# Two triangle layers, a global layer and a convolution: last weights moved, the first layer's scale on VectorE, inverse root by Ln and Exp

## Chip, cores and metric

The kernel runs on one core of one Trainium2 chip. The metric is the time of one execution on the device in microseconds, the median of the runs shown. TensorE (PE, with PEld for its weight loads), VectorE (DVE), ScalarE (ACT), GpSimd (POOL) and SyncE (SP, which issues the DMAs) work in parallel, each in the order of its own program, and wait for one another through semaphores.

## The reference, cut to what matters

The input x is (2, 64, 64, 256) in float32. Four layers follow one another: a triangle attention layer (L0), a global attention layer (L1), a second triangle layer (L2), and a depthwise 3x3 convolution with its centre tap masked, plus its own input (L3).

```
def _L0_conv_ref(x_in, Wq, Wk, Wv1, Wv2, Wo, ln_agg_g, ln_agg_b, W1, b1, W2, b2, ln_out_g, ln_out_b):   # L2 is the same
    q, k, v1, v2 = (x_in @ W).reshape(B, N, N, H, d_k) for each of Wq, Wk, Wv1, Wv2
    scores = jnp.einsum('bilhd,bljhd->biljh', q, k) / np.sqrt(d_k)
    att = jax.nn.softmax(scores, axis=2)
    out = jnp.einsum('biljh,bilhd,bljhd->bijhd', att, v1, v2)
    h = x_in + out.reshape(B, N, N, E) @ Wo
    h = _layer_norm(h, ln_agg_g, ln_agg_b)
    mlp = jax.nn.relu(h @ W1 + b1) @ W2 + b2
    return _layer_norm(mlp + h, ln_out_g, ln_out_b)

def _layer_norm(x, g, b):
    return (x - m) * jax.lax.rsqrt(v + EPS) * g + b

def _L3_conv_ref(x, kernel):
    out = depthwise 3x3 convolution of x with kernel, centre tap masked, padding 'SAME'
    return out + x
```

with N = 64, E = 256, H = 8, d_k = 32, F = 512. The convolution pads with zeros.

## The kernel before, in words

`conv_seq_kernel` calls `triangle_layer` ("tri0"), `global_layer`, `triangle_layer` ("tri2") and `conv_layer`; each stores its output to DRAM and the next loads it.

A triangle layer goes over the two batches (`nc.Fori(0, B)`), and each pass has two stages. Stage 1 (lines 267 to 453) makes scores, their maxima and v2 for the whole batch, in 16 groups of rows. Stage 2, the **pair stage**, takes 32 pairs of rows; a pair is 128 tokens. Everything the prediction speaks of in the two triangle layers is in the pair stage.

Per pair, the sum over l of att, v1 and v2 is made in 16 **units** of 16 channels each. For a unit, VectorE (line 763) or GpSimd (line 844) multiplies v2 (in SBUF) by the probabilities into a product buffer, and TensorE multiplies that by v1 laid out on block diagonals (line 587, 32 matmul records a unit). The string `UNITS = "DDDPDPDPDPDDPDPD"` says who makes which: ten of VectorE (D0 to D9) and six of GpSimd (P0 to P5). VectorE reads the probabilities from PSUM, GpSimd from SBUF. Each engine has two product buffers, so D2 waits until TensorE is done with D0's, P2 until it is done with P0's, and so on (`product_free`). TensorE takes the units in the order of the string; D0 and D1 come first, then the output projection of the pair before, then D2, P0, D3, P1, and so on to P5 and D9, the last.

The rest of the work of a pair is spread over later steps. In step n of `body(n, prep, units, dense, last, i)`, the units are those of pair n; `prep` prepares the probabilities of pair n + 1 (the exponentials, line 689; the normalization, lines 787 and 790; the transposes, 639; the copies, 714 and 715); `dense` handles pair n - 1 (projection 602, residual 781, first layer norm, w1 at 663); `last` handles pair n - 2 (relu 682, w2 at 613, the last layer norm, output). Steps run from n = -1 to 33. Units and `last` meet in n = 2 to 31; n = 32 and 33 only drain. The order on each engine is written out by hand in its `body`; the loop over the middle pairs has two steps in it.

The inverse roots of both layer norms are made together, in 128x2: ScalarE takes `Sqrt` of variance plus epsilon (line 700), VectorE its reciprocal (814), a Newton step in three instructions (816, 818, 822) and the shift (824). Then ScalarE makes hn (line 708, Identity with a per-row scale and shift), copies the next pair's probabilities (714, 715), and makes the output `on` (line 720) in SBUF. GpSimd multiplies `on` by the weight `out_g` (line 857) and adds `out_b` (859), both 128x256, behind its six products, and SyncE stores it (545). A table load for the exponentials and one for the root stand in each step on ScalarE.

```
                        if units:
                            for u in range(0, 6):
                                unit(n, u)
                        if last:
                            pool.wait_ge(s["on_ready"], after(old))
                            nc.gpsimd.tensor_tensor(on, on, out_g[:, :], ALU.mult).then_inc(s["scaled"], 1)
```

The convolution keeps a batch's image transposed in SBUF with a border of zeros. Per group of 8 rows (8 groups a batch), TensorE transposes the loaded tokens (line 1463), ScalarE copies them into the image (1499, two instructions), VectorE multiplies and sums six taps for each half of the channels (1528, 12 instructions) and ScalarE makes the products of the last two taps (1492); TensorE transposes back and sums (1475, 1476), ScalarE copies (1508), SyncE stores.

## Time and profile before

| | us |
|---|---|
| median of 3 runs | 4877.38 |
| lowest and highest | 4875.4 and 4878.2 |
| the profiled execution, its own time | 4879.9 |
| its span, from the first to the last instruction | 4878.2 |

The mean granted TensorE clock of the profiled execution is 0.967 of full speed. All rows of this document are from profiled executions. The page gives totals by engine; the table by stage gives busy time by stretch; the timeline gives single instructions or runs of like ones, merged: start, length, engine, line, operation, output and inputs, and in brackets the idle time of that engine just before it and who ended it. "x2" behind a row means two instructions that follow one another, and the length covers both. Names such as tri_work or tri_psum stand for both triangle layers; what lies in tri_work are the product buffers, the probabilities and the pair's small tiles.

### The profile page before, as it was taken

What the parts mean: (1) busy time and instruction counts of PE and PEld (TensorE: products, weight loads), DVE (VectorE), ACT (ScalarE), POOL (GpSimd) and SP (SyncE); (2) the same over time, 40 slices, a digit from 0 to 9 for tenths busy, and PEclk for the clock granted to TensorE, in tenths of its full rate; (3) what the DMA queues carried; (4) which work ended last, traced back from release to release, by engine and by line L of the source; (5) the groups of instructions that cost most, each with busy time, mean ns of one, the idle gap of its engine ahead of it and who ended that gap; (6) DMA issues with size and microseconds to landing.
All of it is one profiled execution on the core that took longest, in us unless ns stands there. A gap on an engine that the chain in (4) does not pass through costs nothing. (4 is left out here: it accounts for less than half of the span.)

```text
span 4878.2 us, 211646 instructions
## 1 busy us (share of the span) xinstructions
PE 4541.5 (93%) x88144; PEld 3832.1 (79%) x88144; DVE 3454.6 (71%) x5697; ACT 2387.2 (49%) x6168; POOL 2174.4 (45%) x1145
## 2 busy tenths in 40 slices
PE   8899978999969999999899999998899979999967
PEld 7788867888846888888578888886788867788856
DVE  3799954899845666666656666663699953899966
ACT  4577744667623333333233333333577744677633
POOL 0799941999941000000310000000599960999920
PEclk9999999999989999999999999999999989999978
DMA  3000021000021000000200000002000012000012
GB/s 91 19 25 26 25 61 48 24 25 25 24 85 49 13 16 16 13 16 13 91 30 16 14 15 16 16 10 80 27 26 25 25 46 63 24 25 26 25 60 86
DMA packets 189072, 165.77 MB, mean 34 GB/s; under 512 B 26577, under 2 KB 183761, under 8 KB 188881
## 3 DMA queue, kind: packets, MB, share of 16 engines
q1 hardware_dynamic: 188880, 163.09, 11.2%
q8 instruction: 135, 2.21, 0.2%
q14 instruction: 57, 0.46, 0.0%
HBM read 112.69 MB, written 50.33 MB: 33 GB/s over the span
## 5 line engine op out<-in xcount | busy, mean ns | idle before, releaser
L844 POOL TENSOR_TENSOR tri_work<-tri_v,tri_work 128x1024 f32<-128x1024 f32 x768 | 1802.9, 2377 | 71.4 <-PE tri_psum L587 68.9
L763 DVE TENSOR_TENSOR tri_work<-tri_v,tri_psum 128x1024 f32<-128x1024 f32 x1280 | 1502.9, 1216 | 180.4 <-PE tri_psum L587 166.2
L587 PE MATMUL tri_psum<-tri_work 128*32 128x64 f32 x65536 | 1111.7, 221 | 47.5 <-issue 27.3
L587 PEld LDWEIGHTS tri_psum<-tri_work 128*32 128x32 f32 x65536 | 968.6, 110 | 207.6 <-issue 81.3
L1285 ACT ACTIVATE global_work<-global_psum 128x512 f32<-128x512 f32 x512 | 305.7, 597 | 996.0 <-PE global_psum L1244 996.0
L1263 PE MATMUL global_psum<-global_v_parts,global_pT_high 128*128 128x512 f32 x2048 | 767.4, 409 | 5.1 <-DVE global_pT_low L1344 4.6
L1363 POOL TENSOR_TENSOR global_work<-global_work,global_bp 128x256 f32<-128x256 f32 x64 | 45.9, 736 | 1569.5 <-DVE global_work L1320 1559.1
L1326 DVE TENSOR_REDUCE global_work<-global_work 128x1 f32<-128x512 f32 x512 | 349.5, 683 | 432.5 <-ACT global_work L1285 432.5
L1266 PE MATMUL global_psum<-global_v_parts,global_pT_low 128*128 128x256 f32 x2048 | 573.6, 280 | 0.0
L1263 PEld LDWEIGHTS global_psum<-global_v_parts,global_pT_high 128*128 128x128 f32 x2048 | 384.3, 188 | 97.0 <-DVE global_pT_low L1344 20.2
L1244 PE MATMUL global_psum<-global_k_high,global_q_high 128*128 128x512 f32 x1024 | 419.4, 410 | 15.4 <-DVE global_q_low L1303 12.6
L1244 PE MATMUL global_psum<-global_k_high,global_q_low 128*128 128x512 f32 x1024 | 406.1, 397 | 0.0
L1244 PE MATMUL global_psum<-global_k_low,global_q_high 128*128 128x512 f32 x1024 | 405.0, 395 | 0.0
L1266 PEld LDWEIGHTS global_psum<-global_v_parts,global_pT_low 128*128 128x128 f32 x2048 | 387.8, 189 | 2.8
L1344 DVE TENSOR_TENSOR global_pT_low<-global_psum,global_pT_high 128x512 fp32r<-128x512 f32 x512 | 354.0, 691 | 17.6
L170 DVE CAST global_pT_high<-global_psum 128x512 fp32r<-128x512 f32 x512 | 349.8, 683 | 22.8 <-PE global_psum L1254 22.8
L1291 ACT ACTIVATE global_work<-global_work 128x1024 f32<-128x1024 f32 x256 | 291.4, 1141 | 76.0 <-DVE global_work L1332 76.0
L689 ACT ACTIVATE tri_psum<-tri_scores,tri_neg_max 128x64 f32 (+1 forms) x1024 | 307.1, 300 | 11.7 <-PEq L281 10.3
L1254 PE MATMUL global_psum<-eye,global_work 128*128 128x128 f32 x2048 | 306.3, 272 | 3.8 <-ACT global_work L1291 3.8
L1254 PEld LDWEIGHTS global_psum<-eye,global_work 128*128 128x128 f32 x2048 | 253.3, 140 | 65.3 <-ACT global_work L1291 4.6
L851 POOL MEMSET tri_work<- 128x8192 f32 x4 | 27.7, 6925 | 619.3 <-POOLq L281 619.3
L700 ACT ACT_TABLE_LOAD x120 | 154.0, 1283 | 266.0 <-DVE tri_psum L807 265.9
(135 smaller groups left out, 6999.5 us busy)
## 6 DMA issues: line engine op xcount, KB each, us to landing
tri_work<-in_x SPq DMA_DIRECT2D x192, 128.0 KB, 2.0
tri_work<-x SPq DMA_DIRECT2D x192, 128.0 KB, 2.0
x<-tri_work SPq DMA_DIRECT2D x128, 128.0 KB, 1.7
tri_work<-in_x SPq DMA_DIRECT2D x128, 64.0 KB, 2.2
global_work<-x SPq DMA_DIRECT2D x16, 512.0 KB, 4.5
xn<-global_work SPq DMA_DIRECT2D x16, 512.0 KB, 5.0
qT<-global_work SPq DMA_DIRECT2D x32, 256.0 KB, 2.1
global_work<-qT SPq DMA_DIRECT2D x64, 128.0 KB, 2.2
```

Source lines behind the costliest of these rows:

```text
L170: return lib.tensor_copy(to, of)
L587: mm = nc.tensor.matmul(psum[32 * g:32 * g + 32, OW, to:to + N], v1_diag[:, at_diag:at_diag + 32], src[:, at_ * N:at_ * N + N], start=(u = ...
L689: ins = nc.scalar.activation(psum[:, T, c * N:c * N + N], scores_i[:, r, bass.ds((i + 1) * 2 + ii, 1), :].rearrange("p a l -> p (a l)"), A ...
L763: nc.vector.tensor_tensor(prod_d[k % 2].rearrange("p (d j) -> p d j", d=CU), v2[:, c:c + CU, :], psum[:, A[n.slot], head * N:(head + 1) * ...
L844: nc.gpsimd.tensor_tensor(prod_p[k % 2].rearrange("p (d j) -> p d j", d=CU), v2[:, c:c + CU, :], a_sb[n.slot][:, h * N:(h + 1) * N].unsque ...
L1244: mm = nc.tensor.matmul(psum[:, SB[c % 2], :], q_part[:, nxt.slot, k, :], k_part[:, k, keys], start=(k == 0 and at_ == 0), stop=(k == KC - ...
L1254: mm = nc.tensor.transpose(psum[:, TB[c % 2], t * P:t * P + P], rows[n.slot][:, c * BANK + t * P:c * BANK + (t + 1) * P], eye)
L1263: nc.tensor.matmul(psum[:, O[n.slot], :], pT_high[:, c % PT_SLOTS, t * P:t * P + P], v_parts[:, kt, :], start=(kt == 0), stop=False, skip_ ...
L1266: mm = nc.tensor.matmul(psum[:, O[n.slot], 0:E], pT_low[:, c % PT_SLOTS, t * P:t * P + P], v_high[:, kt, :], start=False, stop=(kt == KT - ...
L1285: nc.scalar.activation(rows[nxt.slot][:, c * BANK:(c + 1) * BANK], psum[:, SB[c % 2], :], ACT.Copy).then_inc(s["scores_copy"], 1)
L1326: nc.vector.tensor_reduce(maxima[:, c:c + 1], rows[nxt.slot][:, c * BANK:(c + 1) * BANK], AX_X, ALU.max).then_inc(s["chunk_max"], 1)
L1344: nc.vector.tensor_tensor(pT_low[:, c % PT_SLOTS, :], psum[:, TB[c % 2], :], pT_high[:, c % PT_SLOTS, :].bitcast(F32), ALU.subtract).then_ ...
```

## The change

- Second triangle layer: it stores (x - mean) / root without weight and bias; SyncE waits for `on_ready`, ScalarE's output. The convolution's image copy applies both, as per-partition scale and bias of an Identity, since in the transposed image a channel is a partition. Two small loads bring weight and bias into SBUF in the convolution's set-up. The zero border is not touched by it.
- First triangle layer: the multiply by `out_g` moves from GpSimd to VectorE, between D8 and D9, where it waits for `on_ready`; GpSimd waits for `scaled` and adds `out_b`.
- Both: Ln of variance plus epsilon and Exp of -0.5 times that give the inverse root, on ScalarE; VectorE's reciprocal goes, its Newton step and shift stay. One load of a table set that has Ln and Exp stands ahead of the pair stage, and the loads inside the loop are gone.

```
-def triangle_layer(nc, consts, x, w, out, name):
+def triangle_layer(nc, consts, x, w, out, name, scaled):
...
-            def after_root(n, nth=5, per=5):
+            def after_root(n, nth=4, per=4):
...
                     def store(m, i):
-                        sp.wait_ge(s["out_ready"], after(m))
+                        sp.wait_ge(s["out_ready"] if scaled else s["on_ready"], after(m))
...
                             if last:
                                 act.wait_ge(s["mean2"], after(old))
-                            nc.scalar.activation(root, var_of, ACT.Sqrt, bias=eps).then_inc(s["root"], 1)
+                            nc.scalar.activation(log, var_of, ACT.Ln, bias=eps).then_inc(s["log"], 1)
+                            act.wait_ge(s["log"], after_root(n, 1, 1))
+                            nc.scalar.activation(near, log, ACT.Exp, scale=-0.5).then_inc(s["root"], 1)
...
-                            act.wait_ge(s["rstd"], after_root(n, 5))
+                            act.wait_ge(s["rstd"], after_root(n, 4))
...
+                    nc.scalar.preload_act_table_set("natural_log_exp_and_others")
                     pair_steps(act, body)
...
                         if dense or last:

                             dve.wait_ge(s["root"], after_root(n, 1, 1))
-                            nc.vector.reciprocal(near, root).then_inc(s["rstd"], 1)
+                            nc.vector.scalar_tensor_tensor(tmp1, var_of, EPS_TRI, near, ALU.add, ALU.mult).then_inc(s["rstd"], 1)
                             dve.wait_ge(s["rstd"], after_root(n, 1))
-                            nc.vector.scalar_tensor_tensor(tmp1, var_of, EPS_TRI, near, ALU.add, ALU.mult).then_inc(s["rstd"], 1)
+                            nc.vector.scalar_tensor_tensor(tmp2, tmp1, -0.5, near, ALU.mult, ALU.mult).then_inc(s["rstd"], 1)
...
                         if units:
                             unit(n, 8)
+                        if last and scaled:
+                            dve.wait_ge(s["on_ready"], after(old))
+                            nc.vector.tensor_tensor(on, on, out_g[:, :], ALU.mult).then_inc(s["scaled"], 1)
+                        if units:
                             unit(n, 9)
...
-                        if last:
-                            pool.wait_ge(s["on_ready"], after(old))
-                            nc.gpsimd.tensor_tensor(on, on, out_g[:, :], ALU.mult).then_inc(s["scaled"], 1)
+                        if last and scaled:
                             pool.wait_ge(s["scaled"], after(old))
                             nc.gpsimd.tensor_tensor(on, on, out_b[:, :], ALU.add
                                                     ).then_inc(s["out_ready"], 1)
...
-def conv_layer(nc, consts, x, taps, out):
+def conv_layer(nc, consts, x, weight, bias, taps, out):
...
-                sp.wait_ge(s["taps_in"], 16 * KC + CREDIT)
+                for dst, src in ((norm_g, weight), (norm_b, bias)):
+                    sp.dma_start(dst[:, :], src.rearrange("(k p) -> p k", p=P), allow_slow_non_contiguous=True).then_inc(s["taps_in"], 16)
+                sp.wait_ge(s["taps_in"], 16 * (KC + 2) + CREDIT)
...
                                 nc.scalar.activation(img[:, k, bass.ds((i + 2) * 8 + 1, 8), 1:N + 1],
-                                                     psum[:, 2 * nxt.slot + k, :].rearrange("p (r c) -> p r c", c=N), ACT.Copy
+                                                     psum[:, 2 * nxt.slot + k, :].rearrange("p (r c) -> p r c", c=N), ACT.Identity,
+                                                     bias=norm_b[:, k:k + 1], scale=norm_g[:, k:k + 1]
                                                      ).then_inc(s["image_copy"], 1)
...
-        triangle_layer(nc, consts, x, l0, x1, "tri0")
+        triangle_layer(nc, consts, x, l0, x1, "tri0", True)
         global_layer(nc, consts, x1, l1, xn, q_dram, x2)
-        triangle_layer(nc, consts, x2, l2, x3, "tri2")
-        conv_layer(nc, consts, x3, taps, out)
+        triangle_layer(nc, consts, x2, l2, x3, "tri2", False)
+        conv_layer(nc, consts, x3, l2["ln_out_g"], l2["ln_out_b"], taps, out)
```

Two places of the built programs. VectorE, pair loop of the first layer, from D6 to D9; line 763 is a product, what waits for unit_mm waits for a free product buffer. Before:

```order
L763 TENSOR_TENSOR tri_work<-tri_v,tri_psum 128x1024 [waits tri0_unit_mm]
L762 REGISTER_ALU
L763 TENSOR_TENSOR tri_work<-tri_v,tri_psum 128x1024 [waits tri0_unit_mm]
L813 ISA
L814 RECIPROCAL tri_small<-tri_small 128x2 [waits tri0_root]
L815 ISA
L816 SCALAR_TENSOR_TENSOR tri_psum<-tri_psum,tri_small 128x2 [waits tri0_rstd]
...
L822 SCALAR_TENSOR_TENSOR tri_small<-tri_psum,tri_small 128x2 [waits tri0_on_ready]
L823 REGISTER_ALU
L824 SCALAR_TENSOR_TENSOR tri_small<-tri_psum,tri_small 128x2 [waits tri0_rstd]
L762 REGISTER_ALU
L763 TENSOR_TENSOR tri_work<-tri_v,tri_psum 128x1024 [waits tri0_unit_mm]
L762 REGISTER_ALU
L763 TENSOR_TENSOR tri_work<-tri_v,tri_psum 128x1024 [waits tri0_unit_mm]
```

VectorE at the same place, changed (line 763 is now 767):

```order
L817 ISA
L818 SCALAR_TENSOR_TENSOR tri_psum<-tri_psum,tri_small 128x2 [waits tri0_root]
...
L824 SCALAR_TENSOR_TENSOR tri_small<-tri_psum,tri_small 128x2 [waits tri0_on_ready,tri0_hn_ready,tri0_rstd]
L825 REGISTER_ALU
L826 SCALAR_TENSOR_TENSOR tri_small<-tri_psum,tri_small 128x2 [waits tri0_rstd]
L766 REGISTER_ALU
L767 TENSOR_TENSOR tri_work<-tri_v,tri_psum 128x1024 [waits tri0_unit_mm]
L831 TENSOR_TENSOR tri_work<-tri_work,tri_out_g 128x256 [waits tri0_on_ready]
L766 REGISTER_ALU
L767 TENSOR_TENSOR tri_work<-tri_v,tri_psum 128x1024 [waits tri0_unit_mm]
```

The reciprocal is gone, and between D8 and D9 stands a multiply that waits for ScalarE's output of two pairs back. GpSimd, behind its six products, in the first layer before:

```order
L844 TENSOR_TENSOR tri_work<-tri_v,tri_work 128x1024
L856 REGISTER_ALU
L857 TENSOR_TENSOR tri_work<-tri_work,tri_out_g 128x256
L859 TENSOR_TENSOR tri_work<-tri_work,tri_out_b 128x256
L842 REGISTER_ALU
```

and changed:

```order
L850 TENSOR_TENSOR tri_work<-tri_v,tri_work 128x1024
L862 REGISTER_ALU
L863 TENSOR_TENSOR tri_work<-tri_work,tri_out_b 128x256
L848 REGISTER_ALU
```

One of the two instructions behind the products is gone; in the second layer both are.

## Rows read from the trace of the kernel before

**Rows 1.** The page, busy time, share of span and count of each engine.
```profile
PE 4541.5 (93%) x88144; PEld 3832.1 (79%) x88144; DVE 3454.6 (71%) x5697; ACT 2387.2 (49%) x6168; POOL 2174.4 (45%) x1145
```

**Rows 2.** The table by stage: stretch, busy us of PE, PEld, DVE, ACT, POOL, clock.
```profile
800.00:1000.00 200.00, 182.61 (x5882) 155.93 (x5884) 155.85 (x232) 122.31 (x380) 158.25 (x77) 0.97 0.08 23
1000.00:1200.00 200.00, 200.00 (x7035) 172.92 (x7028) 181.70 (x279) 141.63 (x446) 196.30 (x102) 1.00 0.08 25
...
4300.00:4500.00 200.00, 200.00 (x7035) 172.44 (x7038) 181.10 (x279) 141.75 (x446) 196.19 (x102) 1.00 0.08 25
```

**Rows 3.** The timeline of one pair, first layer: start us, us, engine, line, operation.
```profile
603.93 2.35 DVE L763 TENSOR_TENSOR tri_work<-tri_v,tri_psum 128x1024 f32<-128x1024 f32 x2 [1.11 <-PE tri_psum L587]
...
605.30 1.98 PEld L587 LDWEIGHTS tri_psum<-tri_work 128*32 128x32 f32 x128 [0.33 <-DVE tri_work L763]
...
606.52 9.36 POOL L844 TENSOR_TENSOR tri_work<-tri_v,tri_work 128x1024 f32<-128x1024 f32 x4 [0.21 <-PE tri_psum L587]
...
612.26 0.38 ACT L704 ACTIVATE tri_work<-tri_psum 128x256 f32<-128x256 f32 x1
...
612.92 0.16 DVE L814 RECIPROCAL tri_small<-tri_small 128x2 f32<-128x2 f32 x1
...
613.80 0.16 DVE L824 SCALAR_TENSOR_TENSOR tri_small<-tri_psum,tri_small 128x2 f32<-128x2 f32 x1
613.89 4.69 DVE L763 TENSOR_TENSOR tri_work<-tri_v,tri_psum 128x1024 f32<-128x1024 f32 x4
...
615.02 0.56 ACT L720 ACTIVATE tri_work<-tri_psum,tri_small 128x256 f32<-128x256 f32 x1
...
615.07 1.99 PE L587 MATMUL tri_psum<-tri_work 128*32 128x64 f32 x128
...
619.69 2.35 DVE L763 TENSOR_TENSOR tri_work<-tri_v,tri_psum 128x1024 f32<-128x1024 f32 x2 [1.11 <-PE tri_psum L587]
```

**Rows 4.** The same, VectorE alone, at D9.
```profile
615.03 1.21 DVE L763 TENSOR_TENSOR tri_work<-tri_v,tri_psum 128x1024 f32<-128x1024 f32 x1
```

**Rows 5.** The same, TensorE alone, at the units of D3 and of D9.
```profile
606.34 0.64 PE L587 MATMUL tri_psum<-tri_work 128*32 128x64 f32 x30
...
616.43 0.63 PE L587 MATMUL tri_psum<-tri_work 128*32 128x64 f32 x32
```

**Rows 6.** The groups by line, one of ScalarE's two table loads of a pair.
```profile
L700 ACT ACT_TABLE_LOAD x120 | 154.0, 1283 | 266.0 <-DVE tri_psum L807 265.9
```

**Rows 7.** VectorE's products (least/median/most ns), and a multiply-sized group of stage 1.
```profile
L763 DVE TENSOR_TENSOR tri_work<-tri_v,tri_psum x1280: 1207/1214/1223, 155.3 to 4663.7; 128x1024 f32<-128x1024 f32 x183
...
L441 DVE TENSOR_TENSOR tri_neg_max<-tri_neg_max,tri_work 128x256 f32<-128x256 f32 x64 | 27.2, 425 | 2.2
```

**Rows 8.** The timeline of the global layer, where VectorE and GpSimd overlap.
```profile
1405.39 2.34 POOL L1089 TENSOR_TENSOR global_work<-global_work,global_beta 128x1024 f32<-128x1024 f32 x1
...
1405.82 1.92 DVE L156 TENSOR_TENSOR global_work<-global_work 128x4 f32<-128x4 f32 x1
...
1509.08 0.95 DVE L1303 TENSOR_TENSOR global_q_low<-global_work,global_q_high 128x256 fp32r<-128x256 f32 x1
...
1509.02 0.73 POOL L1363 TENSOR_TENSOR global_work<-global_work,global_bp 128x256 f32<-128x256 f32 x1 [0.35 <-DMA global_work<-xn]
```

**Rows 9.** The timeline at the end of the second triangle layer.
```profile
4687.16 0.56 ACT L720 ACTIVATE tri_work<-tri_psum,tri_small 128x256 f32<-128x256 f32 x1 [1.02 <-DVE tri_small L824]
...
4688.60 0.72 POOL L859 TENSOR_TENSOR tri_work<-tri_work,tri_out_b 128x256 f32<-128x256 f32 x1
```

**Rows 10.** The convolution: its first image copies, and who waited for them in all.
```profile
4706.70 1.09 ACT L1499 ACTIVATE conv_image<-conv_psum 128x512 f32<-128x512 f32 x2 [0.62 <-PE conv_psum L1463]
...
4707.92 1.42 DVE L1528 SCALAR_TENSOR_TENSOR conv_acc<-conv_image,conv_tap 128x512 f32<-128x512 f32 x2 [9.63 <-ACT conv_image L1499]
...
  DVE conv_acc L1528: 41.4, 8
```

**Rows 11.** The timeline of the convolution's set-up: issue of the taps' loads.
```profile
4693.62 1.04 SPq L1399 DMA_DIRECT2D conv_tap<-in_L_conv_kernel  x2
```

More of the change, by code:

```diff
@@ L226, in triangle_layer @@
         stats1, stats2 = small[:, 48:54], small[:, 54:60]
-        root, near, rstd, shift = (small[:, 60 + 2 * k:62 + 2 * k] for k in range(4))
+        log, near, rstd, shift = (small[:, 60 + 2 * k:62 + 2 * k] for k in range(4))
         eps = small[:, 70:71]
@@ L243, in triangle_layer @@
                  "o_copy", "wo_mm", "h0_ready", "stats1", "mean1", "stats2",
-                 "mean2", "root", "rstd", "hn_ready", "hT_mm", "hT_copy", "w1_mm",
+                 "mean2", "log", "root", "rstd", "hn_ready", "hT_mm", "hT_copy", "w1_mm",
                  "relu_ready", "w2_mm", "on_ready", "scaled", "out_ready", "out_stored",
@@ L717, in body @@
                         if last:
-                            act.wait_ge(s["rstd"], after_root(n, 5))
+                            act.wait_ge(s["rstd"], after_root(n, 4))
                             act.wait_ge(s["out_stored"], after(old - 1, 16))
@@ L813, in body @@
                             dve.wait_ge(s["root"], after_root(n, 1, 1))
-                            nc.vector.reciprocal(near, root).then_inc(s["rstd"], 1)
+                            nc.vector.scalar_tensor_tensor(tmp1, var_of, EPS_TRI, near, ALU.add, ALU.mult).then_inc(s["rstd"], 1)
                             dve.wait_ge(s["rstd"], after_root(n, 1))
-                            nc.vector.scalar_tensor_tensor(tmp1, var_of, EPS_TRI, near, ALU.add, ALU.mult).then_inc(s["rstd"], 1)
+                            nc.vector.scalar_tensor_tensor(tmp2, tmp1, -0.5, near, ALU.mult, ALU.mult).then_inc(s["rstd"], 1)
                             dve.wait_ge(s["rstd"], after_root(n, 2))
-                            nc.vector.scalar_tensor_tensor(tmp2, tmp1, -0.5, near, ALU.mult, ALU.mult).then_inc(s["rstd"], 1)
-                            dve.wait_ge(s["rstd"], after_root(n, 3))
                             dve.wait_ge(s["hn_ready"], after(prv - 1))
@@ L822, in body @@
                             nc.vector.scalar_tensor_tensor(rstd, tmp2, 1.5, near, ALU.add, ALU.mult).then_inc(s["rstd"], 1)
-                            dve.wait_ge(s["rstd"], after_root(n, 4))
+                            dve.wait_ge(s["rstd"], after_root(n, 3))
                             nc.vector.scalar_tensor_tensor(shift, mean_of, -1.0, rstd, ALU.mult, ALU.mult).then_inc(s["rstd"], 1)
@@ L1382, in conv_layer @@
         tap = sb("tap", [P, KC, 9])
+        norm_g, norm_b = sb("weight", [P, KC]), sb("bias", [P, KC])
         image = sb("image", [P, KC, NP * NP])
```

## Prediction

> **What bounds the kernel now.** First the page's busy times: TensorE is busy for 93% of the span, VectorE for 71%, ScalarE 49%, GpSimd 45% [rows 1]. The second view is the table by stage, for stretches inside the pair loops: in both triangle layers TensorE is busy for all 200 us and GpSimd for 196, VectorE for 181, ScalarE for 142 [rows 2]. With two engines near the top, shares don't tell which one sets the pace.
>
> The third view, the timeline of one pair, does [rows 3]. VectorE's third product (D2) starts at 603.93 us and again at 619.69: a pair takes 15.76 us. GpSimd's last four products (P2 to P5) are one block from 606.52 to 615.88, and what it waited for ahead of it, 0.21 us, was TensorE's release of the buffer of P0. So GpSimd is full only because its work is handed out by TensorE: from that release to the end of P5 it needs 9.36 us, and no time that it saves outside the block moves P5. TensorE's weight loads stand idle for 0.33 us at 605.30, waiting for D2; and D3's unit starts at 606.34, 1.04 us after D2's and two units on, where three units take 1.36 us between 615.07 and 616.43 [rows 3, 5]. With 0.17 us as the usual gap at a change from a wide to a narrow group (an estimate from the PE rows around), that is 0.16 us of wait for D2 and 0.13 for D3, some 0.28 us a pair. TensorE is the bound, GpSimd and VectorE right behind it.
>
> The **slack of VectorE** decides the case. From D2 to D9 it works without a pause, D9 running from 615.03 to 616.24 [rows 4]; TensorE's unit for D9 starts at 616.43 [rows 5]. Where TensorE did wait, for D3, it started 0.06 us after its end (603.93 + 2.35 = 606.28, then 606.34). So D9 is ready 0.13 us early and no more. The 1.11 us in which VectorE is idle come behind D9, ahead of the next D2.
>
> **The change, part by part.**
>
> Table loads and inverse root, both layers. ScalarE loses 120 loads of 1.283 us ahead of the root [rows 6] and nearly as many ahead of the exponentials; it gets one load for each pass through the pair stage, and a second small activation beside the first (about 0.3 us). In the steady state this is worth nothing: the root is needed at 612.92, when VectorE comes to it straight from D7 [rows 3], and its reader has no idle time ahead of it. The price of a new load at the start of a pass is between 0 and 1.28 us for each of four; I take 0, since VectorE and GpSimd first have other set-up work there. VectorE loses the reciprocal, 0.16 us long and 0.19 with the hand-over: the chain of the root ends at 613.77 in place of 613.96, D8 starts at 613.70 and ends at 614.92.
>
> First layer, the scale between D8 and D9. Its input is L720's output, whose end comes 1.62 us after the chain's (613.96 and 615.58): now 615.39. VectorE takes up ScalarE's results 0.13 us after their end (4707.79 and 4707.92 [rows 10]), so it could start at 615.52. It stands still from 614.92, with D9 queued behind. For the multiply itself, 128x256 with both inputs in SBUF, the loop has no row. Such a one takes 0.425 us with GpSimd idle (L441) [rows 7]. With GpSimd at work: L156, a tiny one, starts at 1405.82 under GpSimd's L1089, which ends at 1407.73, and takes 1.92 us; L1303, of the size wanted, starts at 1509.08 under L1363, which ends at 1509.75, and ends 0.28 us after that [rows 8]. Both were held until GpSimd's instruction was over. VectorE's products, with one input in PSUM, are not: 1207 to 1223 ns in all 1280 [rows 7]. Here P5 runs until 615.88. So the multiply ends at 616.16, D9 starts 0.08 us before that end, as neighbours on VectorE do (D8 until 615.11, D9 from 615.03 [rows 3, 4, 7]), and ends at 617.29; TensorE starts on it at 617.35, not at 616.43: **0.92 us late**. Behind it stand the dense layer's matmuls and the next D0, whose release starts D2; all of the loop moves by 0.92 us, to 16.68. It is so wherever units and output meet, in 30 steps (n = 2 to 31) of each of two batches: 60 x 0.92 = **+55 us**. Lower end: no hold; the multiply ends at 615.95, D9 is 0.70 us late, +42. Upper end: TensorE restarts 0.15 us after D9, as it does after D2, and a hand-over of 0.05 us more: 1.05 us, +63. I take the held case, the nearest row in size.
>
> The Trainium skill (SBUF — State Buffer, Who interferes with whom) states that a VectorE instruction with two SBUF inputs contends with a GpSimd one that reads SBUF, the later of them blocking fully, and that one with at most one SBUF input doesn't. By that rule the sum is the held case, without it the +42. The rows of this trace agree with it on both counts.
>
> GpSimd in the first layer loses 0.72 us and gets a wait, which ends 0.28 us behind P5; its bias and P0, P1 follow (0.72 + 4.7 us) and are done at 621.8, before TensorE's next release, now near 623: nothing.
>
> Second layer, steady. GpSimd loses 1.44 us a pair, and P0 and P1 come sooner; P2 still starts on TensorE's release. D8 is 0.19 us sooner, which ends in the wait ahead of D2. **0**; above it the 0.28 us of TensorE's waits, which hang on D2 and D3 and so on TensorE's own release; below it nothing is added.
>
> Drains. The last pair of a batch ends in output, scale, bias, store, one after the other: from the output's end at 4687.72 to the bias's at 4689.32 are 1.60 us [rows 9]. In the second layer the store follows the output, while two steps have a root that is longer by 0.1 us: -1.4 us a batch, **-2.8 us** in all. In the first layer a multiply of 0.43 us replaces one of 0.72, and the root takes that back: 0.
>
> Convolution. The image copy gets two pointer operands. With them 256 columns take 0.56 us (L720), without 0.38 (L704) [rows 3]; the two copies of a group then end 0.37 us later. VectorE waited for them 8 times [rows 10]: 8 x 0.37 = **+3.0 us**, between 0 and 16 x 0.37 = 5.9. The two small loads are issued behind those of the taps, 1.04 us for two [rows 11]: between 0 and 1.0, and I take 0, as both image halves are being cleared meanwhile.
>
> Sum: 55.2 - 2.8 + 3.0 = +55.4 us on the profiled execution's 4879.9 us (span 4878.2) is 4935.3. The median of the runs shown, 4877.4, is 2.5 us below that execution, so the forecast is **4933 us**, slower by 1.1%.
>
> **Rivals.**
>
> No hold (20%). The multiply runs beside P5: +42 - 2.8 + 3.0 on 4877.4 gives 4920 us. For it: only two rows show a hold. Against: both end with GpSimd's instruction.
>
> GpSimd or ScalarE is the true bound (7%), **the faster side**. If the start of GpSimd's block hung on its own work, the 0.72 and 1.44 us taken from it would let TensorE close its waits, 0.28 us in some 124 pairs: -35 us, 4843. The point from which it decides is whether P2 starts without a wait for TensorE, and D9's delay is lost in VectorE's 1.11 us. Against: the 0.21 us ahead of P2, ended by TensorE.
>
> The delay is absorbed (6%). If TensorE's ends, which are modelled, hide some 0.9 us of slack ahead of D9's unit, only drains and convolution stay: 4878. Against: its waits for D2 and D3 show at 0.1 us each.
>
> A slower clock (7%). TensorE gets a pause of 0.9 us in every 16.7. In full loops the granted clock is 1.00; in the stretch from 800 to 1000 us, which has longer pauses, it is 0.97 [rows 2]. At 0.97 the first layer's 1000 us of loops take 30 us more: 4962.
>
> **How the numbers follow.** The forecast has 60%; its own bounds (42 to 63 for the step, 0 to 5.9 and 1.0 for the convolution) give 4917 to 4945. The range takes in the case without a hold, with a convolution term of 0 and 0.15 us less a pair: 4908; above, 4948, where a late restart and a new load at the start of each pass come together. Left out are the faster, the absorbed and the slow-clock case, 20%. About 0.2% (10 us) is what a measurement of this kernel can tell from no change. Faster 0.08, same 0.06 (the absorbed), slower 0.86.
>
> **What would show it.** First layer's pairs of 16.6 to 16.7 us, the second's of 15.7 to 15.8; the multiply at 0.6 to 0.7 us, ending 0.28 us behind P5, in place of 0.43; some 0.6 us of idle VectorE ahead of it, ended by ScalarE's output; TensorE idle ahead of the last unit only in the first layer; GpSimd down from 98% to near 90% in the loops of both layers, with nothing gained from it in the second. The forecast is wrong if the first layer's pair stays at 15.76 us, or if the second's falls below 15.6.

## The result, and the profile after

The changed kernel takes 4933.7 us (median, 4927.3 to 4939.0), the kernel before 4876.4 beside it: a ratio of 1.0115, 95% interval 1.0102 to 1.0127, slower by 1.2%. The profiled execution took 4939.0 us, with a span of 4937.4, at the top of those runs; before's was 4879.9 us, with 4878.2.

The page's first part, busy time of each engine, and the table by stage (stretch, busy us of PE, PEld, DVE, ACT, POOL, clock, DMA share, GB/s), of the changed kernel:

```profile
PE 4555.5 (92%) x88144; PEld 3840.2 (78%) x88144; DVE 3481.2 (71%) x5629; ACT 2120.0 (43%) x6068; POOL 2038.7 (41%) x953
```
```profile
1000.00:1200.00 200.00, 191.05 (x6657) 163.66 (x6646) 178.54 (x264) 104.64 (x408) 176.57 (x85) 1.00 0.08 24
...
4300.00:4500.00 200.00, 200.00 (x7031) 173.04 (x7028) 180.57 (x270) 110.34 (x422) 179.49 (x78) 1.00 0.08 26
```

The busy times hardly show the loss: VectorE has 27 us more than its 3455 and TensorE 14 more than its 4542, while ScalarE has lost 267 us of its 2387 and GpSimd 136 of 2174 [rows 1]. The table by stage shows where the time went. In the first triangle layer (1000 to 1200 us) TensorE has gone from 200 to 191.05 us of 200 [rows 2], in the second it is still full. GpSimd fell from 196 to 177 and 179 us, and in the second layer that buys nothing.

The timeline of one pair of the first layer, VectorE's rows (start us, us, engine, line, operation, idle time ahead with what ended it):

```profile
610.88 2.35 DVE L767 TENSOR_TENSOR tri_work<-tri_v,tri_psum 128x1024 f32<-128x1024 f32 x2 [1.08 <-PE tri_psum L588]
...
620.46 0.16 DVE L826 SCALAR_TENSOR_TENSOR tri_small<-tri_psum,tri_small 128x2 f32<-128x2 f32 x1
620.55 1.22 DVE L767 TENSOR_TENSOR tri_work<-tri_v,tri_psum 128x1024 f32<-128x1024 f32 x1
622.27 0.85 DVE L831 TENSOR_TENSOR tri_work<-tri_work,tri_out_g 128x256 f32<-128x256 f32 x1 [0.50 <-ACT tri_work L723]
623.05 3.47 DVE L767 TENSOR_TENSOR tri_work<-tri_v,tri_psum 128x1024 f32<-128x1024 f32 x3
627.60 2.35 DVE L767 TENSOR_TENSOR tri_work<-tri_v,tri_psum 128x1024 f32<-128x1024 f32 x2 [1.08 <-PE tri_psum L588]
```

GpSimd's rows of the same pair:

```profile
613.46 9.38 POOL L850 TENSOR_TENSOR tri_work<-tri_v,tri_work 128x1024 f32<-128x1024 f32 x4 [1.59 <-PE tri_psum L588]
623.21 0.73 POOL L863 TENSOR_TENSOR tri_work<-tri_work,tri_out_b 128x256 f32<-128x256 f32 x1 [0.36 <-DVE tri_work L831]
```

TensorE's rows around the unit of D9:

```profile
622.01 1.55 PE L588 MATMUL tri_psum<-tri_work 128*32 128x64 f32 x96
624.31 0.65 PE L588 MATMUL tri_psum<-tri_work 128*32 128x64 f32 x32 [0.75 <-DVE tri_work L767]
```

Read them in this order. D2 starts at 610.88 and again at 627.60: a pair of 16.72 us, where it was 15.76 [rows 3]. Behind D8 VectorE stands still for 0.50 us until ScalarE's output (L723) is there. The multiply (L831) starts at 622.27 and ends at 623.12; GpSimd's P5 ends at 613.46 + 9.38 = 622.84, 0.28 us before that. It is so throughout: 58 of the layer's 64 multiplies start inside a product of GpSimd, with between 0.35 and 1.01 us of it left, and every one of the 58 ends 0.28 to 0.29 us after it. D9 starts 2.50 us after D8 (1.14 before), and TensorE is idle for 0.75 us ahead of its unit. GpSimd has 1.59 us of idle time ahead of P2, ended by TensorE.

The group of the multiplies (busy us, mean ns, idle ahead), and ScalarE's groups of the new root with the table loads that are left:

```profile
L831 DVE TENSOR_TENSOR tri_work<-tri_work,tri_out_g 128x256 f32<-128x256 f32 x64 | 50.0, 782 | 32.6 <-ACT tri_work L723 32.6
```
```profile
L701 ACT ACTIVATE tri_small<-tri_psum,tri_small 128x2 f32<-128x2 f32 x132 | 34.6, 262 | 510.6 <-DVE tri_psum L811 494.0 <-DVE tri_psum L807 16.5
L703 ACT ACTIVATE tri_small<-tri_small 128x2 f32<-128x2 f32 x132 | 26.8, 203 | 4.1
...
L391 ACT ACT_TABLE_LOAD x4 | 5.1, 1283 | 67.6 <-PE tri_psum L341 67.6
L756 ACT ACT_TABLE_LOAD x4 | 5.1, 1283 | 9.9 <-PEq L282 9.9
```

The convolution's image copies of the changed kernel, one line's instructions (ns least/median/most, who waited for them):

```profile
L1506 ACT ACTIVATE conv_image<-conv_psum,conv_bias,conv_weight x32: 759/772/781, 4759.1 to 4909.8; 128x512 f32<-128x512 f32 x16, 128x512 f32 x16
...
  DVE conv_acc L1536: 46.6, 8
```

A copy takes 772 ns where it took 597, and VectorE waited 5.2 us longer for them, again 8 times [rows 10].

The balance of the two profiled executions, each part taken from the starts of the first and the last product of each of the four passes (two in each triangle layer) and of the convolution's first instruction, in us, after less before: the first layer's two loops 537.4 + 534.9 against 510.2 + 508.5, **+53.6**; the second layer's two loops 508.7 + 509.6 against 511.0 + 510.4, -3.1; the drain ahead of the convolution 27.5 against 30.0, -2.5; the convolution 189.9 against 184.6, +5.3; all between the loops +5.7. Half of the last, 2.8, lies between the first layer's last product and the second layer's first, where the change touches only the drain, the root and the table loads; over the twelve kernels profiled here this part takes from 2115.2 to 2122.0 us, so a few us there say nothing. The sum, 59.0, is the difference of the spans, 59.2, but for rounding.

### The profile page after: what moved, and what is told of

The parts are those of the page before. It is cut to its first block and busy times, and to the rows that moved or that the text cites. A ratio compares the mean times of both kernels' runs of the same rounds, so it can differ in the third digit from the quotient of the medians.

```text
span 4937.4 us, 211232 instructions
## 1 busy us (share of the span) xinstructions
PE 4555.5 (92%) x88144; PEld 3840.2 (78%) x88144; DVE 3481.2 (71%) x5629; ACT 2120.0 (43%) x6068; POOL 2038.7 (41%) x953
## 5 line engine op out<-in xcount | busy, mean ns | idle before, releaser
L588 PE MATMUL tri_psum<-tri_work 128*32 128x64 f32 x65536 | 1124.6, 221 | 87.9 <-DVE tri_work L767 48.0
L690 ACT ACTIVATE tri_psum<-tri_scores,tri_neg_max 128x64 f32 (+1 forms) x1024 | 325.2, 318 | 0.0
L664 PE MATMUL tri_psum<-tri_work,tri_w 128*128 128x128 f32 x2048 | 269.6, 286 | 4.3 <-ACT tri_work L729 3.6
```

Source lines behind the costliest of these rows:

```text
L588: mm = nc.tensor.matmul(psum[32 * g:32 * g + 32, OW, to:to + N], v1_diag[:, at_diag:at_diag + 32], src[:, at_ * N:at_ * N + N], start=(u = ...
L690: ins = nc.scalar.activation(psum[:, T, c * N:c * N + N], scores_i[:, r, bass.ds((i + 1) * 2 + ii, 1), :].rearrange("p a l -> p (a l)"), A ...
```

## Experiments

Edits are shown against the changed kernel unless said otherwise. "A pair" is the median distance of D2's starts in a pass. Ratios are to the kernel before on the same chip, where it took 4872.0 us for the first four, 4869.2 for the next four, 4876.7 for the last two.

**1. The multiply back on GpSimd** (e1_scale_on_gpsimd).

```diff
-  # VectorE, between D8 and D9
-  dve.wait_ge(s["on_ready"], after(old))
-  nc.vector.tensor_tensor(on, on, out_g[:, :], ALU.mult).then_inc(s["scaled"], 1)
+  # GpSimd, ahead of the bias
+  pool.wait_ge(s["on_ready"], after(old))
+  nc.gpsimd.tensor_tensor(on, on, out_g[:, :], ALU.mult).then_inc(s["scaled"], 1)
```

> The changed kernel with one part undone: in the first layer GpSimd multiplies by the weight again, right behind P5. Theory (the whole loss is the late D9): the first layer's pair goes back from 16.72 to 15.76 us, the time to about 4878 us. Rival A (the new root, the lost table loads or the convolution's copy carry a good part of the loss): the pair stays above 15.9 us or the time above 4890 us. Rival B (GpSimd or ScalarE was the bound, so the shorter GpSimd program of the second layer and the missing table loads give a gain that the late D9 had covered): below 4860 us.

4872.6 us, ratio 0.9997 (0.9987 to 1.0006); pairs of 15.76 us in all passes. The whole loss sits in the multiply's place. The new root, the loads that are gone, the fold and GpSimd's shorter second layer are together worth nothing that can be measured.

**2. The multiply in its place, with one input in PSUM** (e2_scale_from_psum). ScalarE writes the output back over its PSUM input, and VectorE multiplies from there; the wait for the store moves with the tile, and TensorE waits for the multiply before it writes that tile again (neither shown).

```diff
-  nc.scalar.activation(on, psum[:, X, 0:E], ACT.Identity, ...)
+  nc.scalar.activation(psum[:, X, 0:E], psum[:, X, 0:E], ACT.Identity, ...)
-  nc.vector.tensor_tensor(on, on, out_g[:, :], ALU.mult).then_inc(s["scaled"], 1)
+  nc.vector.tensor_tensor(on, psum[:, X, 0:E], out_g[:, :], ALU.mult).then_inc(s["scaled"], 1)
```

> The changed kernel with the multiply where it is, between D8 and D9 of VectorE, but its input written by ScalarE into PSUM, so that it has one input in SBUF. Theory of the hold (two SBUF inputs wait for the end of GpSimd's P5): the multiply takes 0.42 to 0.45 us beside P5, D9 comes 0.2 us sooner than now, the first layer's pair takes about 16.5 us and the time is about 4921 us. Rival (the hold is no matter of where the inputs lie, or doesn't decide): the multiply stays near 0.8 us and the time at 4934 us.

4904.8 us, ratio 1.0059 (1.0042 to 1.0076); pairs of 16.37 and 16.45 us. Its multiplies, first their group, then one in VectorE's timeline:

```profile
L833 DVE TENSOR_TENSOR tri_work<-tri_psum,tri_out_g 128x256 f32<-128x256 f32 x64 | 27.2, 425 | 37.2 <-ACT tri_psum L724 37.2
```
```profile
624.35 1.22 DVE L768 TENSOR_TENSOR tri_work<-tri_v,tri_psum 128x1024 f32<-128x1024 f32 x1
626.15 0.42 DVE L833 TENSOR_TENSOR tri_work<-tri_psum,tri_out_g 128x256 f32<-128x256 f32 x1 [0.58 <-ACT tri_psum L724]
626.50 3.47 DVE L768 TENSOR_TENSOR tri_work<-tri_v,tri_psum 128x1024 f32<-128x1024 f32 x3
```

GpSimd's block of P2 to P5 runs over it from 617.18 to 626.55, and the multiply takes 0.42 us all the same, as all 64 do (423 to 426 ns): with one input in PSUM there is no hold. D9 starts 2.15 us after D8 in place of 2.50, and that is what a pair gains (16.72 - 16.37). So of the 0.96 us of a pair about 0.3 was the hold and 0.6 to 0.7 is waiting for ScalarE plus the multiply itself. The direction was as expected, the size was not: 4921 us and 0.2 us a pair were said. The multiply became 0.43 us shorter (0.85 to 0.42) and starts 0.08 us later behind D8 (0.58 us of idle time for 0.50), which is the 0.35.

**3. The multiply behind D9** (e3_scale_behind_d9).

```diff
   if units:
       unit(n, 8)
+      unit(n, 9)
   if last and scaled:
       dve.wait_ge(s["on_ready"], after(old))
       nc.vector.tensor_tensor(on, on, out_g[:, :], ALU.mult).then_inc(s["scaled"], 1)
-  if units:
-      unit(n, 9)
```

> The changed kernel with the multiply behind D9 instead of ahead of it. Theory (what costs is D9 queued behind the multiply, not the multiply's work): VectorE's idle time of about 1 us ahead of D2 takes it in, the pair of the first layer takes 15.76 us and the time is about 4878 us. Rival (VectorE has become the bound, or the multiply now delays D0 and D1 and with them the next pair, or GpSimd's later bias delays P0): the pair takes 16.0 us or more, the time is 4895 us or more.

4874.9 us, ratio 1.0003 (0.9993 to 1.0012), pairs of 15.76 us. Its multiplies, first their group, then one in VectorE's timeline, then GpSimd's rows at it:

```profile
L833 DVE TENSOR_TENSOR tri_work<-tri_work,tri_out_g 128x256 f32<-128x256 f32 x64 | 26.8, 418 | 3.4 <-ACT tri_work L723 3.4
```
```profile
613.91 0.42 DVE L833 TENSOR_TENSOR tri_work<-tri_work,tri_out_g 128x256 f32<-128x256 f32 x1
```
```profile
611.47 2.39 POOL L850 TENSOR_TENSOR tri_work<-tri_v,tri_work 128x1024 f32<-128x1024 f32 x1
614.40 0.73 POOL L863 TENSOR_TENSOR tri_work<-tri_work,tri_out_b 128x256 f32<-128x256 f32 x1 [0.55 <-DVE tri_work L833]
```

One product earlier or later decides over some 55 us. Behind D9 the multiply lies in VectorE's idle time ahead of D2, ScalarE's output is long there, and P5 is over at 613.86. All 64 multiplies take 0.42 us (416 to 426 ns). GpSimd's bias waits for the multiply, so GpSimd is idle while VectorE multiplies.

**4. The old root back, the multiply left between D8 and D9** (e4_sqrt_again).

```diff
-  nc.scalar.activation(log, var_of, ACT.Ln, bias=eps).then_inc(s["log"], 1)
-  act.wait_ge(s["log"], after_root(n, 1, 1))
-  nc.scalar.activation(near, log, ACT.Exp, scale=-0.5).then_inc(s["root"], 1)
+  nc.scalar.activation(log, var_of, ACT.Sqrt, bias=eps).then_inc(s["root"], 1)
...
+  nc.vector.reciprocal(near, log).then_inc(s["rstd"], 1)
...
-  nc.scalar.preload_act_table_set("natural_log_exp_and_others")
```

> The changed kernel with Sqrt, reciprocal and the two table loads a pair put back, the multiply between D8 and D9 as it is. The output is then ready about 0.19 us later, yet still before the end of P5. Theory of the hold: the end of the multiply is set by P5, so the pair stays at 16.72 us and the time at about 4934 us, and the lost table loads are shown to be worth nothing. Rival (the length of VectorE's and ScalarE's chain sets D9): 0.19 us in each of 60 pairs more, about 4945 us. Rival (table loads cost on the path): 4950 us or more.

4923.0 us, ratio 1.0100 (1.0083 to 1.0117), pairs of 16.72 us, the changed kernel's to the hundredth. The group of its multiplies, one in VectorE's timeline, and GpSimd's block at it:

```profile
L830 DVE TENSOR_TENSOR tri_work<-tri_work,tri_out_g 128x256 f32<-128x256 f32 x64 | 38.1, 595 | 32.4 <-ACT tri_work L721 32.4
```
```profile
617.28 0.66 DVE L830 TENSOR_TENSOR tri_work<-tri_work,tri_out_g 128x256 f32<-128x256 f32 x1 [0.50 <-ACT tri_work L721]
```
```profile
610.61 7.05 POOL L849 TENSOR_TENSOR tri_work<-tri_v,tri_work 128x1024 f32<-128x1024 f32 x3
```

The multiply starts later and is shorter by as much, 595 ns on average in place of 782. It ends at 617.94, and GpSimd's P5 at 610.61 + 7.05 = 617.66: 0.28 us again, and 0.28 to 0.29 in all 60 multiplies that start inside a product of GpSimd, with 0.15 to 0.43 us of it left. Their end hangs on P5, not on their start. That is a hold, and the new root, 0.19 us faster, runs into it. The kernel before was 4.4 us faster on this chip than where the changed kernel ran, and the intervals of the two ratios overlap: nothing shows that the new root gains or loses anything here.

**5. The order of the units, with the multiply behind D9** (e5_p_first). In experiment 3 TensorE still waits for D2 and D3. Here TensorE takes P0 ahead of D2 and P1 ahead of D3. Against experiment 3:

```diff
-  UNITS = "DDDPDPDPDPDDPDPD"
+  UNITS = "DDPDPDDPDPDDPDPD"
```

> The change with the multiply behind D9 and the units of a pair taken by TensorE in the order DDPDPDDPDPDDPDPD instead of DDDPDPDPDPDDPDPD, so that P0 stands ahead of D2 and P1 ahead of D3. Theory: with the multiply behind D9 a pair of 15.76 us is set by VectorE's products at its start, for which TensorE waits some 0.28 us, and these waits go when a product of GpSimd stands between: 15.48 to 15.62 us a pair in the second layer; in the first, where GpSimd's bias instruction (0.73 us) delays P1, about 15.7; total 4845 to 4862 us. Rival: TensorE's work itself or the two product slots set the pair: 15.76 in both layers, 4875 us. A third: P0 and P1 come too late and cost more than they save: a pair over 15.8, total over 4880.

4857.5 us, ratio 0.9975 (0.9965 to 0.9986); pairs of 15.67 us in the first layer and 15.65 in the second. The groups by line in the stretch from 1000 to 1200 us, TensorE's weight loads of the units, first of experiment 3, then of this one:

```profile
L588 PEld LDWEIGHTS tri_psum<-tri_work 128*32 128x32 f32 x6548 | 95.6, 110 | 15.1 <-DVE tri_work L767 6.5 <-issue 4.4
```
```profile
L588 PEld LDWEIGHTS tri_psum<-tri_work 128*32 128x32 f32 x6576 | 96.0, 110 | 14.0 <-issue 8.7 <-DVE tri_work L767 2.2
```

Idle time ended by VectorE's products falls from 6.5 to 2.2 us, and issue time rises from 4.4 to 8.7. Single rows show why: the weight loads of the first four units behind the output projection (in experiment 3 those of D2, P0, D3, P1), of experiment 3, then of this one:

```profile
1015.72 1.98 PEld L588 LDWEIGHTS tri_psum<-tri_work 128*32 128x32 f32 x128 [0.33 <-DVE tri_work L767]
```
```profile
1010.98 1.90 PEld L588 LDWEIGHTS tri_psum<-tri_work 128*32 128x32 f32 x128 [0.33 <-issue]
```

The gap ahead of them is 0.33 us with D2 as the first unit, and 0.33 us with P0, when the trace shows nothing that is waited for. So it was no wait for D2 that cost anything: in 13 pairs these are the 4.3 us that change their name. What goes is the gap ahead of D3, and the four units take 1.90 us (1.83 in the next pair) instead of 1.98. All idle time goes from 15.1 to 14.0 us in some 13 pairs, and about 0.1 us a pair is what is gained, not the 0.28 that the prediction counted as TensorE's waits. The total lies in the range expected, the second layer's pair (15.48 to 15.62 us) does not.

**6. The same order in the kernel before** (e6_before_p_first; against the kernel before, the same line).

> The kernel before, with that order of units alone. Its GpSimd carries the multiply as well as the bias in both layers, so P1 is ready only about when TensorE would have taken D3. Theory (the loop's start binds): 15.70 to 15.76 us a pair, total 4863 to 4877 us, a small part of what the changed kernel gets from it. Rival: GpSimd's two instructions have slack there too, then the gain is the same as in the changed kernel, 15.5 to 15.6 in both layers, about 4845 us, and the freed GpSimd was worth nothing.

4861.3 us, ratio 0.9982 (0.9973 to 0.9992); pairs of 15.67 us in the first layer, from 15.67 to 15.78 by turns, 15.73 on average, in the second. The first layer gains what experiment 5 does, with GpSimd doing multiply and bias: there my expectation failed, P1 was not too late. In the second layer GpSimd hardly waits for TensorE any more (0.3 us of idle time ahead of 77 products in the stretch from 4300 to 4500 us, 2.9 in the kernel before), and the same holds in the first (0.2 us from 1000 to 1200), so its own work and what that waits for now set its pace. In the second layer its multiply waits for ScalarE's output (L720) for 1.4 us ahead of 12 of them, against 0.9 us for 13 in the first layer: most of the 0.05 us a pair by which the second layer is slower. GpSimd's products and its multiply in the second layer, by groups:

```profile
L844 POOL TENSOR_TENSOR tri_work<-tri_v,tri_work 128x1024 f32<-128x1024 f32 x77 | 180.9, 2379 | 0.3
...
L857 POOL TENSOR_TENSOR tri_work<-tri_work,tri_out_g 128x256 f32<-128x256 f32 x12 | 8.8, 736 | 1.4 <-ACT tri_work L720 1.4
```

**7. Without the fold** (e7_no_fold; against experiment 3).

```diff
-  ..., ACT.Identity, bias=norm_b[:, k:k + 1], scale=norm_g[:, k:k + 1])
+  ..., ACT.Copy)
...
-  triangle_layer(nc, consts, x2, l2, x3, "tri2", False)
+  triangle_layer(nc, consts, x2, l2, x3, "tri2", True)
```

> The multiply behind D9 and the new root, but the second layer's last weight and bias applied in the layer again and not in the convolution's image copy. It prices the fold by itself. If the copy with two pointer operands is what lengthened the convolution, its phase falls from some 189 back to 184.6 us, with the copy at 0.60 us again, and the drain ahead of it grows from 27 to 29 or 30 us: total within 3 us of 4875. Rival: the convolution's 5 us come from something else in the change (its tables, its placement), then its phase stays at 189. The second layer's pairs stay at 15.76 in either case, since its multiply then stands where it costs the first layer nothing.

4869.3 us, ratio 1.0000 (0.9990 to 1.0009), pairs of 15.76 us in both layers. The copy is back at 0.60 us and the convolution takes 187.1 us, where 184.6 was expected. Over all kernels profiled it takes 184.6 to 187.1 us without the fold (five, mean 186.0) and 188.7 to 189.9 with it (seven, mean 189.4): the fold costs it 3.4 us. The drain ahead of it takes 27.1 to 30.0 us without the fold (mean 29.0) and 26.1 to 28.5 with it (mean 27.4), which gives back 1.6.

**8. The bias moved behind P1** (e8_p_first_bias_later; against experiment 5). GpSimd's loop over the pairs starts two steps later for it, in both layers, and the last pair's bias follows in the last step (neither shown).

```diff
   if units:
       unit(n, 0)
       unit(n, 1)
+  if scaled: # bias of the pair that ended one step ago
+      add_bias(old - 1)
+  if units:
       for u in range(2, 6):
           unit(n, u)
-  if last and scaled:
-      add_bias(old)
```

> The kernel with P0 ahead of D2 and P1 ahead of D3, and GpSimd's bias of the finished output behind the next step's P1 instead of ahead of its P0. Theory: P0 and P1 are then no later in the first layer than in the second, and both layers run at the second layer's pair of that order, 15.5 to 15.6 us; total 4840 to 4855 us, the fastest of all so far. Rival: the order of units gives nothing and the bias only moved: 15.76, 4875 us. If the bias in the middle delays P2 to P5 as much as it did P0, the first layer stays at some 15.7.

4930.9 us, ratio 1.0128 (1.0111 to 1.0145): a miss by 80 us, and the clearest sight of the hold. Pairs of 17.00 us in the first layer, 15.65 in the second, where the loop is rearranged as well but there is no multiply and no bias. The group of the multiplies, VectorE's timeline at one, and GpSimd's and TensorE's rows of that pair:

```profile
L833 DVE TENSOR_TENSOR tri_work<-tri_work,tri_out_g 128x256 f32<-128x256 f32 x64 | 142.3, 2223 | 3.4 <-ACT tri_work L723 3.4
```
```profile
608.69 2.43 DVE L833 TENSOR_TENSOR tri_work<-tri_work,tri_out_g 128x256 f32<-128x256 f32 x1
611.04 4.60 DVE L767 TENSOR_TENSOR tri_work<-tri_v,tri_psum 128x1024 f32<-128x1024 f32 x4
```
```profile
608.47 4.88 POOL L850 TENSOR_TENSOR tri_work<-tri_v,tri_work 128x1024 f32<-128x1024 f32 x2 [0.16 <-PE tri_psum L588]
613.30 0.74 POOL L871 TENSOR_TENSOR tri_work<-tri_work,tri_out_b 128x256 f32<-128x256 f32 x1
```
```profile
612.52 0.65 PE L588 MATMUL tri_psum<-tri_work 128*32 128x64 f32 x32 [0.84 <-DVE tri_work L767]
613.43 0.65 PE L588 MATMUL tri_psum<-tri_work 128*32 128x64 f32 x32 [0.26 <-DVE tri_work L767]
```

With no bias behind P5 that waits for the multiply, GpSimd goes straight on to P0 (608.47). The multiply, started at 608.69 inside P0, is held until it is over and takes 2.43 us in place of 0.42 (2.42 to 2.62 in 56 of the 64, each ending 0.28 us after GpSimd's product); D0 and D1 stand behind it, and TensorE idles 0.84 and 0.26 us for them. The wait in front of the bias, a loss by its look, is what kept the two engines apart. The expectation's other rival, a bias in the middle that delays P2 to P5, is not what costs here: GpSimd waits 1.81 us for TensorE ahead of P2.

**9, 10. Experiment 5 without the fold, and that with the old root** (e9_p_first_no_fold: the edit of 7 on experiment 5; e10_p_first_old_root: on top of it the edit of 4).

> The multiply behind D9 and P0, P1 ahead of D2, D3, with the second layer's weight and bias back in the layer. Theory: the fold costs the convolution 3 to 4 us (its phase was 184.6 to 187.1 us in three kernels without it and 188.7 to 189.9 in five with it) and gives the drains nothing that shows, as the second layer's multiply and bias stand where nobody waits: pairs of 15.65 to 15.68 us in both layers, convolution 185 to 187 us, total 3 to 4 us below the same kernel with the fold (ratio 0.9975 to the kernel before), so a ratio of 0.9965 to 0.997, 4853 us where the kernel before takes 4869. Rival: GpSimd's bias delays P1 in the second layer too, its pair goes from 15.65 to 15.68 or more, and with the longer drain that takes the 3 us back: the same 0.9975.

> The kernel just described, with the square root by ScalarE's Sqrt and VectorE's reciprocal and so all table loads back: what is left of the change is the multiply on VectorE behind D9. Theory: the root's way is worth nothing in the loop while VectorE still waits about 1 us for TensorE ahead of D2, so 15.65 to 15.7 us a pair and within 5 us of the kernel with the new root. Rival: with a shorter loop VectorE's 0.19 us more now reach D8 and D9, and TensorE waits for them: 15.75 us or more a pair, some 10 us slower, as the second layer of the kernel before did with the same order of units (15.77).

Experiment 9 gave 4862.8 us, ratio 0.9974 (0.9963 to 0.9986), pairs of 15.68 us in all passes. The total is the rival's. Against experiment 5 the convolution takes 186.6 us for 189.6, the second layer's two loops 3.5 us more (1013.4 against 1009.9) and the drain 1.5 more. Only part of the 3.5 is shown to belong to the fold: the second layer's pair is 0.02 to 0.03 us longer, 1 to 2 us in all, and the first layer's loops, which are the same program in both, differ by 3.0 us as well. Within the intervals of the two ratios, some 5 us each way, the fold neither gains nor costs in this version. Experiment 10 gave 4870.2 us, ratio 0.9987 (0.9978 to 0.9997), pairs of 15.79 to 15.80 us; again the rival, 7 us slower than experiment 9 on the same chip, though the intervals of the two ratios overlap. The same view as in 5, of the stretch from 1000 to 1200 us, first of 9, then of 10, the bias instruction on GpSimd:

```profile
L863 POOL TENSOR_TENSOR tri_work<-tri_work,tri_out_b 128x256 f32<-128x256 f32 x13 | 9.6, 735 | 11.3 <-DVE tri_work L833 11.3
```
```profile
L862 POOL TENSOR_TENSOR tri_work<-tri_work,tri_out_b 128x256 f32<-128x256 f32 x13 | 9.5, 732 | 12.8 <-DVE tri_work L832 12.8
```

In both, nearly all of GpSimd's waiting is for the multiply (0.2 and 0.1 us are left ahead of its products), and 1.5 us in 13 pairs is the 0.11 us a pair that separates them. With this order of the units nothing else holds GpSimd up, and a later multiply on VectorE reaches it: from D2's start to the multiply's it is 11.94 us in one pair of experiment 9 and 12.15 in one of experiment 10, where VectorE comes to the reciprocal straight from D7, without a wait for ScalarE:

```profile
1020.29 2.35 DVE L764 TENSOR_TENSOR tri_work<-tri_v,tri_psum 128x1024 f32<-128x1024 f32 x2
1022.56 0.16 DVE L815 RECIPROCAL tri_small<-tri_small 128x2 f32<-128x2 f32 x1
...
1025.72 0.42 DVE L832 TENSOR_TENSOR tri_work<-tri_work,tri_out_g 128x256 f32<-128x256 f32 x1
```

So the 0.2 us are the reciprocal's and not the table loads', as far as these rows show; no run puts one back without the other. The whole of the old root costs 7 us here.

## Why the prediction was right, and where it was not

- **The total**: 4933 us forecast, 4933.7 measured. The first layer's loops came out 1.6 us below their term and the convolution 2.3 above, and the balance has two parts without a term, -3.1 and +5.7 us, so that the last digits agree is luck; the 1.1% is not.
- **TensorE the bound, D9 with 0.13 us of slack**: held. Experiments 1 and 3 move nothing but the multiply and give all of it back. The second layer, with 1.44 us less on GpSimd and no table loads, kept its pair of 15.76 us, as forecast. The 0.28 us of waits for D2 and D3 were read too high. The prediction took 0.17 us as the usual gap at a change from a wide to a narrow group; behind the output projection the gap is 0.33 us also when nothing is waited for (experiment 5), so D2 cost no wait, and only the one for D3, some 0.1 us a pair, could be had.
- **The first layer's step**: 0.92 us forecast, 0.96 measured (16.72 - 15.76); 55.2 us forecast for the loops, 53.6 measured: 27 pairs of a pass lose the full 0.96 us, those at its ends less.
- **The hold**: the end of the multiply, 0.28 us behind P5, came out to the hundredth, in the changed kernel and in experiment 4. Its length was wrong, 782 ns on average and 0.85 in the pair shown where 0.6 to 0.7 was said: the start came 0.2 us sooner than I worked out. Counted from D2's start, ScalarE's output ends after 11.36 us where 11.46 was said, and VectorE takes it up 0.03 us later (622.24, 622.27), not the 0.13 taken from the convolution. Nothing hangs on it, since the end does not depend on the start. The Trainium skill (SBUF — State Buffer, Who interferes with whom) puts it as an exclusive lock between VectorE and GpSimd, which an instruction with at most one SBUF input does not need. The runs agree on both counts: 0.42 us with an input in PSUM under P5, 2.43 us with two in SBUF under P0.
- **The rival without a hold**: 4920 us. Experiment 2 is that case made real, with pairs of 16.37 and 16.45 us where the lower end's 0.70 us gave 16.46. The medians there are 33 us apart where the rival said 43: the two loops grew by 32.8 us in the profile (526.2 + 525.3 against 1018.7), as one of them had the shorter pair, 0.61 us over before's, and the pairs at the ends of a pass lose less than 60 x 0.65 would have it.
- **Convolution**: +3.0 us forecast. The two profiles differ by 5.3, but the kernel before's was the shortest of five; over twelve profiles the fold costs 3.4. The copy was forecast to be 0.18 us longer and is 175 ns longer.
- **Drains**: -2.8 us forecast for both batches; the last one alone went down by 2.5 between the two profiles, by 1.6 on the mean of all. The two groups overlap, so the size is only roughly shown.
- **Table loads and root**: nothing forecast, nothing found in experiments 1 and 3. That is tied to this order of the units; experiment 10 shows 7 us with the other order, by the reciprocal rather than by the loads as far as the rows show.
- **Slower clock**: granted clock 1.00 in the first layer's loops with TensorE at 191 of 200 us. It did not fall.

The fastest versions are 5 and 9, with ratios of 0.9975 and 0.9974, 1.4% below the changed kernel. Most of the 0.25% over the kernel before comes from the order of the units, which alone gives 0.9982 (experiment 6).

## What to carry to other kernels

An instruction that waits for another engine is better put behind the last product that the bound engine needs than ahead of it: ask what the next instruction in that queue is, and how early it is ready (here 0.13 us). Before moving an elementwise operation with two SBUF inputs to VectorE, look at which GpSimd instruction runs over its new place; here it could not end before that one did, and a multiply of 0.42 us came to take 2.4 to 2.6 us. A semaphore wait on GpSimd can be what keeps the two apart, and removing it, or the idle time that it makes, can cost more than it saves.

## What had not been expected of the hardware

- A held multiply ends a fixed time after the instruction that held it: 277 to 287 ns in all 174 cases of the changed kernel and experiments 4 and 8, with anything from 0.15 to 2.34 us of GpSimd's product left at its start.
- The engine that is ahead loses nothing under the hold: in experiment 8 the product over the multiply takes 2.37 us (median of 56), as elsewhere. The product behind it takes 2.55 us, 0.18 more; it starts while the multiply still has its 0.28 us to go.
- A small pause of TensorE in every pair (0.75 us in 16.7) left the granted clock at 1.00.
- Behind the output projection the weight loads of the units stand idle for 0.33 us whether or not something is waited for. The trace puts the gap down to VectorE's product when one lands in it, and to issue when none does, so a releaser's name there is no measure of what its removal gives.
